# A four-layer graph network on one core: residual state held without its row mean, source passes written in a new order

## The chip, the cores and the metric

The kernel runs on one core of a Trainium2 chip. Each core has five engines with queues of their own: TensorE (PE; its weight loads are listed as PEld), VectorE (DVE), ScalarE (ACT), GpSimd (POOL) and SyncE (SP), which issues direct DMAs. POOL issues the indirect ones, the gathers and scatters. Engines meet through semaphores only, and each engine runs its instructions in the order in which they were written. The metric is device time in microseconds (us): the median of the runs of the kernel before is 5288.51.

## The reference

There are 100,000 nodes with 64 features (D) and 50,000 edges sorted by destination. Four layers follow each other, each with a pre-norm and a residual:

```
h = relu(layernorm(x));  x = x + spmm(spmm(h))                  # hop 0, hop 1: weighted sums over edges
h = relu(layernorm(x));  x = x + gcn(h)                         # (sum of h W over edges and loops) + b
h = relu(layernorm(x));  x = x + relu((h + sum h[src]) W1.T + b1) W2.T + b2
h = relu(layernorm(x));  x = x + mlp([h, sum of messages])      # messages = mlp([h[src], h[dst], edge_attr])
layernorm(x) = (x - mean(x)) / sqrt(var(x) + 1e-5)              # over the 64 features, no scale or shift
```

A layernorm looks only at x minus its row mean, so a row can be held as its centred part and one number, its mean. The last output needs both.

## The kernel before

**Tiles.** One tile is 128 partitions x 14 rows x 64 features (128x896, `W` = 896), so a statistic per row is 128x14. Work runs in pairs of tiles, the lanes or tiles 0 and 1. The nodes make 28 pairs ("dense" steps), the 128x392 edge slots 14 pairs (`STEPS`). The stages, with the start of each in the profile, are preparation, hop 0, hop 1, then from 2250 us the *passes*, and from about 3910 us the *last stage* (edge messages and the node update), and an end.

**The passes** (`passes()`, line 504). Each pass mixes one pair of nodes in the dense layers l1 to l3 (l1 is GCN's norm, l2 the second layer's, l3 the last's) with one pair of edge tiles for the edges' sources. There are 14 passes with *source pass 0* (k=0: 1 written out, 13 in a loop), 2 passes with dense work alone, then 14 with *source pass 1* (k=1: 1 written out, 10 in a loop, 3 written out, the last two of which have no dense work). In k=0 POOL gathers rows of x by edge source into `ga`, 14 indirect DMAs of 128 rows each for a tile; DVE and ACT take mean, square, deviation and write the state `h`; SP stores `ga` to `xs1` and `h` to `ms1` (`source_state`, line 681). In k=1 POOL gathers sums from a table, and PE multiplies by the GCN's weight.

**What sets the order.** Nothing is scheduled at run time: each engine has a function `one_pass` that lists its steps (PE, ACT and DVE each have one), and `Ticks` and `Phase` turn the position of a step in that list into the semaphore value that others wait for. POOL's body for the next pair of edge tiles begins with a wait that the states `xs` and `ms` of the pair before have been stored (`f.kept`), since they are read from the buffers that the gather overwrites and `ga` has one buffer per tile. It then issues the 14 gathers of tile 0 and the 14 of tile 1.

**A norm before.** DVE sums the row (`dense_mean`, L1943; `source_mean`, L2019; last stage L1731), subtracts the mean (`dense_centre`, L1951; `source_centre`, L2023; last stage L1734) into a second buffer (`cc`, `zx` or `xc`), ACT squares it, DVE sums the squares, ACT takes the root, DVE its reciprocal and then the maximum with 0 times that. In the last stage four norms are taken per step: d1 and d2, s3, d3.

**Products.** `by_row` (line 1037) writes 7 rows of 64 or 128 columns into each half of a PSUM buffer `mm`: first the bias over 448, 384 or 512 columns (L1045), then one matmul per block of 128 columns of the transposed tile (L1047).

**The last stage** (`last_pass`) has a step of 92.17 us. Its DVE runs a segmented running sum over rows (`running`, L1772) into `x3`, ACT copies `x3` to `acc` (L1555), and POOL scatters. `agg` is the running sum over messages; L2236 adds the second product of the state `ud`; `take_update` (L2177) adds a half of the update, `u0` or `u1`, to `acc`. `u1`'s last matmuls of a step fall into the next step's start, behind ACT's squares of d3.

Of the kernel before, what the change touches and what calls it, by code (L numbers as in the profile page):

```python
# [5 lines left out]
P = 128  # L6
# [15 lines left out]
HB = G // 2  # L22
ROWS = P * T
# [130 lines left out]
def gnn(nc, x, src, dst, edge_attr, edge_weight, W1g, b1g, W2a, b2a, W2b, b2b, mW1, mb1, mW2, mb2, uW1, ub1,  # L154
        uW2, ub2, out):
    ctx = ExitStack()
    with ctx:
# [33 lines left out]
        wg = sb("wg", [P, P])  # L191
        w2a = sb("w2a", [P, P])
        w2b = sb("w2b", [P, P])
# [64 lines left out]
        first_sq = pair("first_sq", unit)  # L258
        cc = pair("cc", [P, G, 3 * D])
# [25 lines left out]
        norm_c = {"l1": [x3[0], x3[1]], "l2": [ccu[q][0] for q in range(2)], "l3": [ccu[q][0] for q in range(2)]}  # L285
        norm_s = {"l1": [full_tile[:, :, :] for full_tile in first_sq], "l2": [ccu[q][1] for q in range(2)],
                  "l3": [ccu[q][1] for q in range(2)]}
        message = first_sq
        norm_t = {"l1": st[4:6], "l2": st[2:4], "l3": st[2:4]}
        lane_c, lane_s = xc, sq  # L290
# [33 lines left out]
        def cols(ap, c, n=G):  # L324

            return ap[:, bass.ds(c, n)].unsqueeze(2).broadcast_to([P, n, D])

# [99 lines left out]
        class Dense:  # L427
            dve = sem("dense_dve_own")
            centred = Ticks(sem("dense_centred"), [("l2", 0), ("l1", 1), ("l3", 1), ("l1", 0), ("l3", 0), ("l2", 1)],
                            [("l2", 0), ("l3", 1), ("l3", 0)])  # L430
            squared = Ticks(sem("dense_squared"), [("l2", 0), ("l1", 1), ("l3", 1), ("l1", 0), ("l3", 0), ("l2", 1)],
                            [("l2", 0), ("l3", 1), ("l3", 0)])
            variance = Ticks(sem("dense_variance"), [("l2", 0), ("l3", 1), ("l1", 1), ("l1", 0), ("l3", 0), ("l2", 1)],
                             [("l2", 0), ("l3", 1), ("l3", 0)])
            deviation = Ticks(sem("dense_deviation"), [("l2", 0), ("l3", 1), ("l1", 1), ("l1", 0), ("l3", 0), ("l2", 1)],
                              [("l2", 0), ("l3", 1), ("l3", 0)])
            rows = Ticks(sem("dense_rows_ready"), [("h2", 0), ("h3", 1), ("h3", 0), ("h1", 1), ("h1", 0), ("h2", 1)],
                         [("h2", 0), ("h3", 1), ("h3", 0)])
            taken = Ticks(sem("dense_taken"), [("x3", 1), ("x3", 0), ("out", 1), ("x2", 1), ("out", 0), ("x2", 0)],
                          [("x3", 1), ("x3", 0), ("out", 1), ("out", 0)])  # L440
            turned = Ticks(sem("dense_turned"), [("h2", 0), ("h3", 1), ("h3", 0), ("h1", 1), ("h1", 0), ("h2", 1)],
                           [("h2", 0), ("h3", 1), ("h3", 0)])
            copied = Ticks(sem("dense_copied"), [("h2", 0), ("h3", 1), ("h3", 0), ("h1", 1), ("h1", 0), ("h2", 1)],
                           [("h2", 0), ("h3", 1), ("h3", 0)])
            product = Ticks(sem("dense_product"), [("h2", 0), ("even", 1), ("odd", 1), ("even", 0), ("h1", 1), ("odd", 0),
                                                   ("h1", 0), ("h2", 1)],
                            [("h2", 0), ("even", 1), ("odd", 1), ("even", 0), ("odd", 0)])
            hidden = Ticks(sem("dense_hidden"), [("h2", 0), ("even", 1), ("odd", 1), ("even", 0), ("odd", 0), ("h2", 1)],
                           [("h2", 0), ("even", 1), ("odd", 1), ("even", 0), ("odd", 0)])
            second = Ticks(sem("dense_second"), [("h2", 0), ("h3", 1), ("h3", 0), ("h2", 1)],  # L450
                           [("h2", 0), ("h3", 1), ("h3", 0)])
# [23 lines left out]
        for k in range(2):  # L475
# [23 lines left out]
                   early=T_EARLY, n=STEPS)  # L499
        tt.load = [sem(f"t_loaded{b}") for b in range(2)]  # L500
# [57 lines left out]
        def _(sp):  # L558
# [23 lines left out]
            for o, s in ((wg[lo, 0:D], W1g), (wg[hi, D:P], W1g), (w2a[lo, 0:D], W2a), (w2a[hi, D:P], W2a),  # L582
                         (w2b[lo, 0:D], W2b), (w2b[hi, D:P], W2b), (m1[:, :], mW1[0:P, :]), (m2[:, :], mW2),
                         (u1[:, :], uW1), (u1s[lo, 0, :], uW1[0:D, :]), (u1s[hi, 1, :], uW1[0:D, :]),
                         (u2[:, :], uW2)):
                sp.dma_start(o, s).then_inc(s_weights, 16)
            for j in range(4):
                sp.dma_start(m1e[DE * j:DE * j + DE, j, :], mW1[P:P + DE, :]).then_inc(s_weights, 16)
            for j, v in enumerate((b1g, b2b, mb2, ub2)):
                for p in range(3):  # L590
                    sp.dma_start(bias_f[p:p + 1, j, :].rearrange("p (r d) -> p r d", d=D),
                                 v.rearrange("(p r d) -> p r d", p=1, r=1).broadcast_to([1, 512 // D, D])).then_inc(s_weights, 16)
# [88 lines left out]
            def source_state(k, i, b):  # L681
                f, at = sp_[k], bass.ds(ecol(i, b) * D, W)
                after.wait_ge(*f.state_ready.at(i, ("x", b)))
                state, rest = ((ga, xs1), (h, ms1)) if k == 0 else ((xw, xs2), (h, hs2))
# [331 lines left out]
        def _(pe):  # L1016
# [20 lines left out]
            def by_row(o, sources, weights, k, signal, key):  # L1037
# [3 lines left out]
                for n_src, src_ in enumerate(sources):  # L1041
                    for c in range(0, HB * w, 512):
                        n = min(512, HB * w - c)
                        at = 512 * n_src + c
                        nc.tensor.matmul(o[:, at:at + n], rows3[:, :], bias[:, k, 0:n], start=True, stop=False)  # L1045
                        for j in range(c // w, (c + n) // w):
# [3 lines left out]


# [134 lines left out]
            def dense_first(j, q):  # L1186
# [4 lines left out]
                by_row(mm[q], [flat(lane_v[q])], wg[:, :], BG, dn.product, ("h1", q))  # L1191
# [12 lines left out]
            def dense_back(j, n, q):  # L1204
# [3 lines left out]
                if n == "h2":  # L1208
                    pe.wait_ge(*dn.hidden.at(j, ("h2", q)))
                    by_row(mm[q], [flat(lane_z[q])], w2b[:, :], B2, dn.second, (n, q))  # L1210
                else:
                    pe.wait_ge(*dn.hidden.at(j, ("odd", q)))
                    by_row(mm[q], [flat(lane_z[q]), flat(lane_v[q])], u2[:, :], BU, dn.second, (n, q))
# [8 lines left out]
            def source_product(i, b):  # L1222
                f = sp_[1]
                pe.wait_ge(*f.copied.at(i, ("v", b)))
                by_row(tp[b], [flat(vt[b])], wg[:, :], BG, f.product, ("v", b))
# [6 lines left out]
            def one_pass(k, i, first, j, l, between=None):  # L1232
                if k == 1:
                    source_turn(i, 1, first)
                    source_turn(i, 0, first)
                    source_product(i, 0)
                    source_product(i, 1)
# [121 lines left out]
        def _(act):  # L1359
# [112 lines left out]
            def one_pass(k, i, first, j, l, between=None):  # L1472
                if k == 1:
                    source_copy(i, 1)
# [842 lines left out]
```

## Time and profile before

| | |
|---|---|
| Runs shown | 5288.51, 5279.8, 5291.18 us; median 5288.51 |
| Profiled execution | 5290.87 us; its span is 5289.1 us, 68034 instructions |
| Busy share of the span | PE 69%, PEld 55%, DVE 65%, ACT 34%, POOL 65% |
| Mean granted clock of TensorE | 0.752 |
| Passes with source pass 0 | 14 passes, 2250.3 to 3015.6 us |
| Two dense passes between | from 3015.65 us |
| Passes with source pass 1 | first DVE step 3125.37, last but one pass from 3805 us |
| Last stage | steps of 92.17 us from about 3910 to 5228 us |

No engine is busy all the time over the span, so the shares say little: stage by stage other engines wait last. A row of a timeline reads start, duration, engine, line, operation, output <- input, shape; a bracket at its end gives how long the engine had been idle and who ended that. Names carry no buffer numbers there. A window's row gives the busy time of each engine inside it and the mean granted clock (PEclk), on which 0.5 is the lower of TensorE's two levels (1.2 and 2.4 GHz) throughout.

### The profile page before, as it was taken

Reading aid. Unit: us, or ns where it says so; the run is one execution under the profiler, and the core shown is the slowest. Engines: PE = TensorE matmul, PEld = TensorE weight load, DVE = VectorE, ACT = ScalarE, POOL = GpSimd, SP = SyncE. Lnnn points to the kernel's source line nnn. Section 1 sums busy time; section 2 is a strip of 40 time slices with the busy share of each in tenths; the row PEclk is TensorE's granted clock in tenths of the full one; section 3 lists DMA queues with packets and bytes.
Section 4 is the critical chain, followed back from the end, with each engine's and each line's share of the span. In section 5 each row is a group of like instructions: output and inputs, shape, how many; then the busy total and the mean of one; then the engine's idle time right before and its main releaser. Section 6 shows DMA issues by size and latency. Waiting matters only on the chain. (4 is left out here: it accounts for less than half of the span.)

```text
span 5289.1 us, 68034 instructions
## 1 busy us (share of the span) xinstructions
PE 3658.4 (69%) x18258; PEld 2927.2 (55%) x18258; DVE 3415.4 (65%) x7361; ACT 1775.4 (34%) x3984; POOL 3419.2 (65%) x2949
## 2 busy tenths in 40 slices
PE   3766666666289999766666667777537777787874
PEld 2444344444189999644444455555426666666763
DVE  5444344444155555488888869999857777777772
ACT  1533444334111111133333333343314433343441
POOL 2777777777578888755545345665654667676654
PEclk9766666666555555588888888898868888888886
DMA  4233323332344444323323223333332322223220
GB/s 142 42 53 53 53 42 53 53 53 38 78 74 69 69 69 69 40 90 102 106 95 110 81 89 127 128 126 134 129 116 63 103 69 79 93 71 102 63 66 19
DMA packets 323086, 424.92 MB, mean 80 GB/s; under 512 B 206679, under 2 KB 224573, under 8 KB 322428
## 3 DMA queue, kind: packets, MB, share of 16 engines
q1 hardware_dynamic: 146956, 335.86, 18.0%
q0 software_dynamic: 176000, 87.72, 13.5%
q14 instruction: 96, 0.79, 0.0%
q8 instruction: 34, 0.56, 0.0%
HBM read 245.54 MB, written 212.59 MB: 87 GB/s over the span
## 5 line engine op out<-in xcount | busy, mean ns | idle before, releaser
L852 POOL DMA_INDIRECT ga<-table,isl x784 | 841.2, 1073 | 271.8 <-issue 231.4
L889 POOL DMA_INDIRECT hop<-acc,osl x392 | 635.7, 1622 | 194.6 <-issue 130.1
L925 POOL DMA_INDIRECT xu<-acc,osl x392 | 620.3, 1582 | 141.6 <-issue 100.5
L1105 PE MATMUL tp<-us,wide 128*128 128x64 f32 x1568 | 341.1, 421 | 348.4 <-DVE us L1754 348.4
L1105 PEld LDWEIGHTS tp<-us,wide 128*128 128x128 f32 x1568 | 336.6, 332 | 354.9 <-issue 354.9
L988 POOL DMA_INDIRECT out_x<-acc,osl x392 | 427.9, 1091 | 133.8 <-issue 114.7
L852 POOL DMA_INDIRECT ga<-xu,isl x392 | 413.3, 1054 | 139.0 <-issue 116.8
L1157 PE MATMUL tp<-us,wide 128*128 128x64 f32 x1568 | 416.8, 422 | 120.0 <-DVE wide L1913 120.0
L1045 PE MATMUL mm<-bias,rows 128*128 128x512 bf16 (+1 forms) x616 | 246.1, 399 | 323.2 <-ACT zx L1379 195.0
L852 POOL DMA_INDIRECT ga<-in_x,isl x392 | 392.0, 1000 | 119.7 <-issue 93.5
L1120 PE MATMUL tp<-xw,cc 128*128 128x394 f32 x784 | 398.1, 602 | 96.0 <-ACT found L1402 95.7
L1157 PEld LDWEIGHTS tp<-us,wide 128*128 128x128 f32 x1568 | 380.0, 332 | 124.5 <-issue 96.3
L1363 ACT ACTIVATE sq<-xc 128x896 f32<-128x896 f32 x196 | 185.9, 949 | 710.8 <-DVE xc L1734 666.8
L1170 PE MATMUL tp<-acc,wide 128*128 128x64 f32 x1560 | 423.4, 427 | 0.8
L1731 DVE TENSOR_REDUCE st<-ga 128x14 f32<-128x896 f32 x28 | 30.4, 1085 | 591.9 <-DMA ga<-in_x,isl 591.9
L1021 PE MATMUL mm<-ident,wide 128*128 128x128 f32 x1176 | 207.5, 336 | 259.9 <-DVE wide L1976 142.6
L1170 PEld LDWEIGHTS tp<-acc,wide 128*128 128x128 f32 x1560 | 371.9, 328 | 20.7 <-ACT acc L1430 5.8
L1430 ACT ACTIVATE acc<-tp,h 128x64 f32<-128x64 f32 x392 | 102.0, 311 | 724.1 <-PE tp L1170 585.0
L1120 PEld LDWEIGHTS tp<-xw,cc 128*128 128x128 f32 x784 | 137.8, 214 | 341.6 <-ACT found L1402 319.5
L1021 PEld LDWEIGHTS mm<-ident,wide 128*128 128x128 f32 x1176 | 173.8, 176 | 275.3 <-DVE wide L1976 150.1
L1045 PEld LDWEIGHTS mm<-bias,rows 128*128 128x128 bf16 x616 | 73.2, 119 | 435.0 <-ACT zx L1379 223.1
L1772 DVE SCALAR_TENSOR_TENSOR acc<-acc,same,h 128x64 f32<-128x64 f32 x782 | 222.6, 285 | 93.8 <-DVE acc L1772 10.7
(320 smaller groups left out, 8951.2 us busy)
## 6 DMA issues: line engine op xcount, KB each, us to landing
wide<-xu SPq DMA_DIRECT2D x84, 448.0 KB, 3.8
zx<-key_rows SPq DMA_DIRECT2D x28, 896.0 KB, 4.6
out_x<-wide SPq DMA_DIRECT2D x56, 448.0 KB, 2.7
table<-acc SPq DMA_DIRECT2D x56, 448.0 KB, 2.4
xin<-xs SPq DMA_DIRECT2D x56, 448.0 KB, 3.7
wide<-table SPq DMA_DIRECT2D x56, 448.0 KB
xu<-in_x SPq DMA_DIRECT2D x25, 1000.0 KB, 5.5
hop<-zeros SPq DMA_DIRECT2D x1, 12544.0 KB, 35.6
```

What stands on the lines that cost most here:

```text
L852: nc.gpsimd.indirect_dma_start(o[:, g, :], None, table, bass.IndirectOffsetOnAxis(idx[:, g:g + 1], 0)).then_inc(s, 16)
L889: nc.gpsimd.indirect_dma_start(hop, bass.IndirectOffsetOnAxis(osl[b][:, g:g + 1], 0), acc[b][:, g, :], None, bounds_check=hop_max, oob_is_ ...
L925: nc.gpsimd.indirect_dma_start(xu, bass.IndirectOffsetOnAxis(osl[b][:, g:g + 1], 0), acc[b][:, g, :], None, bounds_check=all_max, oob_is_e ...
L988: nc.gpsimd.indirect_dma_start(out, bass.IndirectOffsetOnAxis(osl[b][:, g:g + 1], 0), acc[b][:, g, :], None, bounds_check=nodes_max, oob_i ...
L1021: t = nc.tensor.transpose(o[0:w, j * P:j * P + P], blk, ident[:, :])
L1045: nc.tensor.matmul(o[:, at:at + n], rows3[:, :], bias[:, k, 0:n], start=True, stop=False)
L1105: t = nc.tensor.matmul(o[:, g * D:g * D + D], equal[b][:, c, (g % 2) * P:(g % 2) * P + P], us[b][:, c, :], start=n == 0, stop=n == 1)
L1120: f.key_row.raise_by(nc.tensor.matmul(tp[1][:, at:at + KEYS], reach[:, g * P:g * P + P], key_steps, start=True, stop=True), ("g", b, g))
L1157: t = nc.tensor.matmul(o, equal_run[:, 2 * q + n, mine:mine + P], us[b][:, 2 * q + n, :], start=n == 0, stop=alone and n == 1)
L1170: t = nc.tensor.matmul(o, equal_run[:, c, 2 * P + mine:3 * P + mine], passed[:, c, :], start=False, stop=n == 1)
L1363: f.squared.raise_by(nc.scalar.activation(full(lane_s[q]), full(lane_c[q]), ACT.Square), (n, q))
L1772: ins = V.scalar_tensor_tensor(o(g), prev, factor[:, bass.ds(col + g, 1)], msg(g), ALU.mult, ALU.add)
```

## The change

Five things, all in one edit:

1. The weights `wg` and `w2b` lose the row mean of each 64-wide row, which is put into a 65th column (`C` = 65), and so do the biases `BG` and `B2`. Twelve small DVE operations in the preparation do it. Products with these weights come from a new function `by_pair`: 4 matmuls per half instead of 3.5, of 130 columns instead of 128, and a bias of 455 columns. PSUM then holds for each row the centred part and its mean.
2. Since the sum `x + product` of a centred row and a centred product is centred, the norms l2 and l3 of the dense work, the k=1 source norm, and d2, s3 and d3 of the last stage lose both their row sum and their subtraction. l1, d1 and the k=0 source norm keep both, and centre in place (`ga` of the source pass is stored to `xs1` centred).
3. The nodes' means are carried beside in `mean_row` (128x14), by one small DVE operation after each product; in the last stage four small operations per tile and a scan (`mean_run`) are added.
4. `by_row` of the last dense product (`dense_back` of h3) gets two more matmuls of 448 columns per tile, identity times `mean_row` spread over 64 columns, in fp32.
5. In the last stage ACT no longer copies 128x896 twice per step (L1555) but adds `mean_run`'s column as a bias, 14 instructions of 128x64 per tile (L1595 of the changed kernel).

And the written order of `one_pass` on PE, ACT and DVE is new. First the products, the stores of the source state, and PE's new order:

```diff
+            def by_pair(o, src_, weights, k, signal, key):
+                for s in range(2):
+                    at = 512 * s
+                    nc.tensor.matmul(o[:, at:at + HB * C], rows3[:, :], bias[:, k, 0:HB * C], start=True, stop=False)
+                    for j in range(4 * s, 4 * s + 3):
+                        c = at + (2 * j - s * HB) * C
+                        nc.tensor.matmul(o[:, c:c + 2 * C], src_[:, j * P:j * P + P], weights, start=False, stop=False)
+                    c = at + (1 - s) * 6 * C
+                    t = nc.tensor.matmul(o[:, c:c + C], src_[:, 3 * P:4 * P], weights[:, s * C:s * C + C],
+                                         start=False, stop=True)
...
+                        if means is not None:
+                            spread = means[:, n_src:G:2].unsqueeze(2).broadcast_to([P, HB, D])
+                            nc.tensor.matmul(o[:, at:at + n], ident[:, :], spread, start=False, stop=False)
...
-                by_row(mm[q], [flat(lane_v[q])], wg[:, :], BG, dn.product, ("h1", q))
+                by_pair(mm[q], flat(lane_v[q]), wg[:, :], BG, dn.product, ("h1", q))
...
-                state, rest = ((ga, xs1), (h, ms1)) if k == 0 else ((xw, xs2), (h, hs2))
+                state, rest = ((source_c[0], xs1), (h, ms1)) if k == 0 else ((source_c[1], xs2), (h, hs2))
...
+                dense_wide(l, "h2", 1)
+                dense_back(l, "h2", 1)
+                dense_turn(l, "h2", 0)
...
                 dense_first(j, 0)
-                dense_wide(j, "h2", 1)
-                dense_back(j, "h2", 1)
```

ACT's order, and its part of the last stage:

```diff
+                dense_relu(l, "h2", 1)
...
                 dense_copy(j, "h2", 1)
-                dense_relu(j, "h2", 1)
+                dense_square(j, "l2", 0)
...
-                        tt.acc_ready.raise_by(nc.scalar.copy(flat(acc[b]), flat(x3[b])), ("a", b))
+                        act.sem_inc(s_passed, 1)
+                        for g in range(G):
+                            t = nc.scalar.activation(acc[b][:, g, :], x3[b][:, g, :], ACT.Identity,
+                                                     bias=mean_run[b][:, g:g + 1])
+                        tt.acc_ready.raise_by(t, ("a", b))
```

DVE: the preparation, a sum after a product, the order of a pass, and the last stage:

```diff
+                link(V.tensor_reduce(by_node[:, :, D], own_part, X, ALU.add))
+                link(V.tensor_scalar(by_node[:, :, D], by_node[:, :, D], 1.0 / D, None, ALU.mult))
+                link(V.scalar_tensor_tensor(own_part, mean.broadcast_to([P, n, D]), -1.0, own_part, ALU.mult, ALU.add))
...
-                    ins = V.tensor_tensor(flat(lane_y[q]), flat(lane_y[q]), mm[q][:, 0:W], ALU.add)
+                    V.tensor_tensor(by_half(mean_row[q][:, :]), by_half(mean_row[q][:, :]), mean_part(mm[q]), ALU.add)
+                    ins = V.tensor_tensor(halves(lane_y[q]), halves(lane_y[q]), centred_part(mm[q]), ALU.add)
...
+                if k == 0:
+                    source_mean(own, i, 1)
                 if k == 1:
                     source_sum(own, i, 1)
-                dense_mean(own, l, "l2", 0)
-                dense_mean(own, j, "l1", 1)
+                dense_spread(l, "l2", 0)
+                dense_inverse(own, l, "l2", 0)
+                dense_normal(own, l, "l2", 0)
...
+                if k == 0:
+                    source_mean(own, i, 0)
+                dense_mean(own, j, 1)
...
-                if k is not None:
-                    source_mean(own, k, i, 1)
-                dense_centre(own, l, "l3", 0)
                 if k is not None:
                     source_spread(k, i, 0)
-                    source_centre(own, k, i, 1)
-                    source_inverse(own, k, i, 0)
-                dense_spread(l, "l3", 0)
-                if k is not None:
-                    source_normal(own, k, i, 0, first)
...
                 if k is not None:
                     source_spread(k, i, 1)
+                    source_inverse(own, k, i, 0)
+                    source_normal(own, k, i, 0, first)
+                dense_add(l, "out", 1)
...
-                    hd = layer_norm(own, tt, j, "d2", B2K, [full(xd[b]) for b in B2K], [full(h[b]) for b in B2K],
-                                    [[xm[b]] for b in B2K])
+                    hd = layer_norm(own, tt, j, "d2", B2K, [full(xd[b]) for b in B2K], [full(h[b]) for b in B2K])
...
+                        runs[b] = raised(tt.centred, j, ("d3", b),
+                                         V.tensor_tensor_scan(mean_run[b][:, ::-1], st[b][:, 0, ::-1],
+                                                              mean_row[b][:, ::-1], before, ALU.mult, ALU.add))
```

DVE in the loop of source pass 0, kernel before: `ga` is the gathered tile, `sq` its square, `xc` its centred copy, `h0` the state of tile 0. The row sum of tile 1 stands in the middle of the pass, seven rows of work ahead of the state.

```order
L2019 TENSOR_REDUCE st1<-ga1 128x14
L142 REGISTER_ALU
L1951 SCALAR_TENSOR_TENSOR cc0<-st2,wide 128x896
L2027 ISA
L2028 TENSOR_REDUCE st0<-sq0 128x14
L142 REGISTER_ALU
L2023 SCALAR_TENSOR_TENSOR xc1<-st1,ga1 128x896
L2032 RECIPROCAL st0<-st0 128x14
...
L2045 SCALAR_TENSOR_TENSOR h0<-xc0,st0 128x896
```

The same loop in the changed kernel, from its first row on, and the state write far below:

```order
L2062 TENSOR_REDUCE st1<-ga1 128x14
L1999 ISA
L2000 TENSOR_REDUCE st2<-cc0 128x14
L2005 ISA
L2006 RECIPROCAL st2<-st2 128x14
L143 ISA
L2017 SCALAR_TENSOR_TENSOR wide<-wide,st2 128x896
L2029 ISA
L2030 TENSOR_TENSOR mean_row1<-mean_row1,mm1 128x14
L2031 TENSOR_TENSOR wide<-wide,mm1 128x896
...
L2088 SCALAR_TENSOR_TENSOR h0<-ga0,st0 128x896
```

The row sum of gathered tile 1 moved from the middle to the first place of the pass. From it up to and with the write of `h0` there are 31 instructions of DVE in the changed kernel, 22 with a 128x896 operand and 9 of 128x14.

ACT in the loop of the last stage, kernel before: `zx` is also the buffer `x3` here, `st` the deviations of s3, `vt0` the transposed tile for the update's first half (u0).

```order
L1379 ACTIVATE zx<-mm1,bcol 128x896
L1368 ACTIVATE st0<-st0,eps 128x14
L1368 ACTIVATE st1<-st1,eps 128x14
L1554 REGISTER_ALU
L1555 COPY acc0<-zx 128x896
L1555 COPY acc1<-zx 128x896
L1373 REGISTER_ALU
L1374 COPY vt0<-tp0 128x896
```

The same place in the changed kernel:

```order
L1417 ACTIVATE zx<-mm1,bcol 128x896
L1405 REGISTER_ALU
L1406 ACTIVATE st0<-st0,eps 128x14
L1405 REGISTER_ALU
L1406 ACTIVATE st1<-st1,eps 128x14
L1592 REGISTER_ALU
L1595 ACTIVATE acc0<-zx,mean_run0 128x64 x14
L1595 ACTIVATE acc1<-zx,mean_run1 128x64 x14
L1411 REGISTER_ALU
L1412 COPY vt0<-tp0 128x896
```

Two copies became 28 additions at the same place, still between the deviations of s3 and the copy of `vt0`. The order of POOL's and SP's instructions is unchanged.

## Rows read from the trace of the kernel before

**Rows 1.** Windows: us, busy of each engine with instruction counts, clock, DMA share, GB/s.
```profile
2250.30:3015.60 765.30, 493.99 (x2664) 368.12 (x2663) 666.46 (x1064) 292.01 (x393) 397.88 (x398) 0.86 0.31 99
3125.40:3805.00 679.60, 481.20 (x2759) 380.45 (x2759) 621.63 (x943) 260.28 (x350) 401.97 (x360) 0.88 0.37 126
3910.00:5228.00 1318.00, 1011.04 (x5927) 827.66 (x5928) 961.63 (x1650) 520.23 (x726) 819.48 (x795) 0.84 0.25 77
```

**Rows 2.** Timeline of DVE, source pass 0 and the passes between.
```profile
2250.26 2.08 DVE L1943 TENSOR_REDUCE st<-wide 128x14 f32<-128x896 f32 x2
...
2359.52 2.08 DVE L1943 TENSOR_REDUCE st<-wide 128x14 f32<-128x896 f32 x2
...
2379.62 1.09 DVE L1987 TENSOR_TENSOR wide<-wide,mm 128x896 f32<-128x896 f32 x1 [3.73 <-PE mm L1047]
...
2382.76 1.03 DVE L2019 TENSOR_REDUCE st<-ga 128x14 f32<-128x896 f32 x1
...
2388.30 1.08 DVE L2045 SCALAR_TENSOR_TENSOR h<-xc,st 128x896 f32<-128x896 f32 x1
...
3015.65 1.09 DVE L1943 TENSOR_REDUCE st<-wide 128x14 f32<-128x896 f32 x1
...
3064.29 1.09 DVE L1943 TENSOR_REDUCE st<-wide 128x14 f32<-128x896 f32 x1
```

**Rows 3.** Timeline of POOL, gathers of both source passes.
```profile
2259.64 0.94 POOL L852 DMA_INDIRECT ga<-xu,isl  x1 [0.30 <-issue]
...
2393.43 0.19 POOL L848 COPY isl<-map_idx 128x14 int32 x1 [16.47 <-DMA ms<-h]
...
2431.86 0.94 POOL L852 DMA_INDIRECT ga<-xu,isl  x1 [0.30 <-issue]
...
3808.61 1.04 POOL L848 COPY isl<-ptr_i 128x14 int32 x1 [5.17 <-DVE us L2001]
...
3846.45 0.94 POOL L852 DMA_INDIRECT ga<-table,isl  x1 [0.30 <-issue]
```

**Rows 4.** Timeline of DVE, source pass 1.
```profile
3125.37 1.09 DVE L2001 TENSOR_TENSOR us<-hin,ga 128x896 f32<-128x896 f32 x1 [9.50 <-DMA hin<-ms]
...
3805.01 1.09 DVE L2001 TENSOR_TENSOR us<-hin,ga 128x896 f32<-128x896 f32 x1
...
3807.26 1.08 DVE L2001 TENSOR_TENSOR us<-hin,ga 128x896 f32<-128x896 f32 x1
...
3848.95 1.09 DVE L2001 TENSOR_TENSOR us<-hin,ga 128x896 f32<-128x896 f32 x1 [11.77 <-DMA ga<-table,isl]
```

**Rows 5.** Lines by form: count, busy, mean ns, idle before.
```profile
L2036 DVE TENSOR_TENSOR st<-st,dis_s 128x14 f32<-128x14 f32 x28 | 4.9, 174 | 6.8 <-DVE st L2032 6.7
L1430 ACT ACTIVATE acc<-tp,h 128x64 f32<-128x64 f32 x392 | 102.0, 311 | 724.1 <-PE tp L1170 585.0 <-PE tp L1157 95.0 <-DMA xu<-acc,osl 41.1
```

**Rows 6.** Timeline of PE, last stage: products of the update and of messages.
```profile
4526.06 0.56 PE L1045 MATMUL mm<-bias,rows 128*128 128x448 bf16 x1 [9.37 <-ACT zx L1379]
4526.41 3.09 PE L1047 MATMUL mm<-u,zx 128*128 128x64 f32 x14
...
4543.79 1.67 PE L1047 MATMUL mm<-m,zx 128*128 128x64 f32 x14
```

**Rows 7.** Timeline of DVE, one step of the last stage.
```profile
4520.06 2.07 DVE L1731 TENSOR_REDUCE st<-zx 128x14 f32<-128x896 f32 x2
...
4556.04 0.28 DVE L1772 SCALAR_TENSOR_TENSOR cc<-cc,cont,first_sq 128x64 f32<-128x64 f32 x1 [3.00 <-ACT first_sq L1518]
...
4595.89 1.09 DVE L2236 TENSOR_TENSOR wide<-wide,mm 128x896 f32<-128x896 f32 x1 [1.28 <-PE mm L1047]
...
4612.23 2.07 DVE L1731 TENSOR_REDUCE st<-zx 128x14 f32<-128x896 f32 x2
```

**Rows 8.** Timeline of ACT in the same step.
```profile
4591.29 1.77 ACT L1555 COPY acc<-zx 128x896 f32<-128x896 f32 x2
...
4596.65 1.72 ACT L1374 COPY vt<-tp 128x896 f32<-128x896 f32 x2 [3.60 <-PE tp L1021]
```

## What the change is predicted to do

> **What bounds the kernel now.** I read the windows of the three stages that the change touches first [rows 1], then DVE's and POOL's timelines inside one pass of each kind [rows 2 to 4], the lines by form for the prices of small operations [rows 5], and last the timelines of PE, DVE and ACT in one step of the last stage [rows 6 to 8].
>
> In [rows 1] the reader is to see that DVE is the fullest engine of the passes (666.46 of 765.30 us, 621.63 of 679.60) and nobody is full in the last stage (PE 1011 of 1318, DVE 962). So work taken from DVE should shorten the passes, unless something else closes a cycle. [Rows 2, 3] show what that could be. POOL waits 16.47 us for the store of the state `ms<-h`, then gathers two tiles from 2393.43 to 2432.80 (the last issue starts at 2431.86 and takes 0.94): 39.4 us. A k=0 pass lasts 765.4 / 14 = 54.7 us (2250.26 to 3015.65). The gather for the next pass cannot begin before this pass's state is written, and this pass's state needs the row sum of both gathered tiles to have been passed on DVE's queue. That is a closed cycle: row sum of tile 1 at 2382.76, state written at 2388.30 + 1.08 = 2389.38 (6.6 us), POOL starts at 2393.43 (4.05), gathers (39.4), landing. The landing is read from [rows 3, 4], where the last issue ends at 3846.45 + 0.94 = 3847.39 and the waiting DVE starts at 3848.95: 1.56 us. Sum 6.6 + 4.05 + 39.4 + 1.6 = 51.7, just below 54.7: before, the cycle hides behind DVE.
>
> **Source pass 0 in the loop.** The change puts the row sum of tile 1 first in the pass and makes the state the 31st instruction from it, where before it was the 8th. By [rows 2] a row sum costs 2.08 / 2 = 1.04 us; a 128x14 operation costs 0.17 [rows 5]. So from the first row sum to the written state DVE needs at least 22 x 1.04 + 9 x 0.17 = 24.5 us. On top come waits for PE and ACT inside this stretch; the nearest row is the 3.73 us that the addition L1987 waited for a product [rows 2]. I take 2.5, since DVE now comes to it later: 27 us, bounds 24.5 and 30. Nothing of this stretch can be done ahead, as DVE's queue is in order and its head waits for the gather. The cycle is then 27 + 4.05 + 39.4 + 1.56 = 72.0 us (bounds 69.5 and 75). The pass's remaining work, some 49 us in all (54.7 less 8 x 1.04 for the dropped sums and subtractions, plus 0.7 for four small ones, plus some 2 for two more matmuls per tile in PE's chain), fits inside, so the cycle is the period: 13 periods x (72.0 - 54.7) = +225 us. Queued behind the waiting head are all dense steps of the pass, and through them PE, ACT and the dense loads and stores.
>
> Around it: the first pass waits for the first gather, 2259.64 + 0.94 + 1.56 = 2262.1 in place of 2250.3, +12. The last pass is not followed by a gather and takes 49 in place of 54.7, -5.
>
> **The other parts.**
> - Preparation: 12 linked small operations ahead of the weights' use. At 0.17 us and some wait for each other, 5 us; bounds 0 (hidden behind loads) and 9.
> - The two dense passes between, 48.6 us for the first (3015.65 to 3064.29 [rows 2]): each loses 8 x 1.04 and gains 4 x 0.17 on DVE, with a part of it in PE's way: -6 each, -12.
> - Source pass 1: 3125.37 to 3805.01 are 12 passes of 56.6 us [rows 4]. A loop pass loses 12 instructions of 1.04 and gains four small ones: 56.6 - 11.8 = 45 if DVE were all. But here too POOL waits, for the second sum: that sum now ends 6.9 us after the first began (six large operations at 1.08, two small), POOL starts 0.27 later (3808.61 against 3807.26 + 1.08 = 3808.34 [rows 3, 4]), gathers 39.2 and lands in 1.56: 48.0. I take 49: 12 x (49 - 56.6) = -91, bounds -110 and -55. Two written-out passes without the whole of the dense work: -4.
> - Last stage: a step is 4612.23 - 4520.06 = 92.17 us [rows 7]. The row sum and subtraction of d3 stood ahead of ACT's squares and these ahead of ACT's relu for u1: the u1 product begins at 4526.06, 6.0 after the row sum, with PE idle for 9.37 [rows 6, 7]. Now the square follows the running sum at once: about 2.5, -3.5 per step. From the running sum at 4556.04 to the addition at 4595.89 eight more such instructions go, 8.3 us, but most of them lay beside chains of PE and ACT, and what is won there runs into the next item; I take -2. Together -5.5 (bounds -3 and -8), x 14 = -77 (bounds -112 and -42).
> - ACT's 28 additions: the nearest row, a 128x64 instruction with a column as its operand, takes 311 ns alone and 102.0 / 392 = 0.26 us in a row of them [rows 5]: 7.3 to 8.7 us in place of 1.77 [rows 8]. ACT waited 3.60 us before the copy for u0 at 4596.65, and the additions may begin as much earlier as s3's deviations do, two row sums and two subtractions, 4.2 us. 3.60 + 4.2 covers the 5.5 to 6.9 that are added. I cost them at no more than what they have taken from the 8.3 above; without that cover they cost 3.4 a step (rival D).
> - The Trainium skill, "ScalarE: Activation LUTs", "What ACT_TABLE_LOAD costs", puts an instruction with a column as its bias at about 280 ns plus 0.833 ns per element, less 93 ns back to back: an estimate by that page is 240 ns for 64 columns, 6.7 us for 28. By it the sum would come out at about 5324 in place of 5342, as a step would keep some 1.3 us more; the row (0.26 us) is dearer, and I go by the row.
> - Two more matmuls of 448 columns in fp32 for each last dense product: no row of this form; the bias over 448 columns in bf16 took 0.56 at the lower clock [rows 6], a 14-matmul product 3.09. Between 0.5 and 3 us for a tile; it is on the way to the last addition of a pass, where DVE has other work, and counted in the 49 above.
>
> **Sum.** +5 +12 +225 -5 -12 -91 -4 -77 = +53. The profiled execution took 5290.87 (the median of the runs is 2.4 lower), so 5290.87 + 53 = 5344; less the 2.4 it is 5342. With each term between its bounds, mostly independent, the forecast's own range is 5285 to 5400.
>
> **Rivals.**
> *A, the gathers keep up (faster).* If the wait at the head of the pass did not exist, a k=0 pass would take 49: 14 x (49 - 54.7) = -80 in place of +232, 5342 - 312 = 5030. For it: POOL is idle 16.47 us in each pass, so it has the time. Against it: the idle time lies before the state's store and so cannot be used; the store and the gather together would have to take less than 49 - 27 = 22 us, where [rows 2, 3] show 45. Chance 0.08.
> *B, TensorE's clock (a little faster).* The u1 product took 3.09 us for 14 matmuls at 4526.41 after 9.37 us idle, and the same form 1.67 at 4543.79 [rows 6]: the lower and the higher of two levels. If shorter waits keep it at the higher one in the last stage, two such tiles give 2 x (3.09 - 1.67) = 2.8, the biases ahead of them and other products at a low level about 2 more: 5 x 14 = -70, 5272. For it: the idle time before u1 falls by 3.5. Against it: 6 of idle remain, and the mean of the stage is 0.84 already [rows 1]. Chance 0.12. In the Trainium skill, "TensorE: Matmul & The Clock Gate", "What's actually happening", the throttled level is the default and activity releases it; the two rows agree with that (3.09 after a wait, 1.67 within a run of products).
> *C, the gains of source pass 1 and the last stage are larger.* At their bounds (-114 and -112) they give 5342 - 20 - 35 = 5287, and with the k=0 cycle at 69.5 it is 5255: no gain or a small one. Chance 0.10.
> *D, ACT's additions decide the last stage (slower still).* If they can start only where the copies did, 4591.29 + 8.7 = 4600.0 against 4596.65: +3.4 a step, +48 in place of -77, 5467. It decides as soon as the deviations of s3 are not earlier by more than 2. For it: 28 instructions stand ahead of a copy that PE waits for. Against it: four DVE instructions ahead of those deviations go. Chance 0.08. The Trainium skill, "ScalarE: Activation LUTs", "Rules for kernel authors", sends additions to VectorE and not ScalarE; no run here shows it as yet.
>
> **How the numbers follow.** Forecast 0.62, A 0.08, B 0.12, C 0.10, D 0.08. The predicted time is the forecast's, 5342. 5255 to 5420 holds the forecast, C and B; outside lie A, D and little else. A run tells differences from 0.2%, or 10.6 us, so faster means below 5278: A, half of B, half of C and a few hundredths of the forecast, 0.22; same 0.10; slower 0.68.
>
> **What would show it.** In the changed trace: DVE idle at L2062 in each k=0 pass, released by the gather's DMA (about 20 us), a period there near 72 (wrong if under 60); POOL's copy of the next indices about 31 us after that row sum; k=1 periods near 49, with POOL idle a few us; last-stage steps near 86.7 with L1595 at 7 to 9 us and the u0 copy behind it; PE's first matmul of u1 at most 3 us after the running sums. If the k=0 period is below 55, the cycle that carries the forecast is misread and the time will be below 5100.

## The result and the profile after

The changed kernel took 5351.78 us (median of 4 runs, 5344.18 to 5353.78) against 5286.82 for the kernel before (4 runs): a ratio of 1.0122, 95% interval 1.0104 to 1.0139, so 65 us slower; 5342 had been forecast. Its profiled execution has a span of 5350.1 us, 61.0 more than before. By stretches of that span:

| stretch | before | after | difference | forecast |
|---|---|---|---|---|
| up to DVE's first step of source pass 0 (L1943, after L2062) | 2250.26 | 2268.37 | +18.1 | +17 |
| 13 periods of source pass 0 | 710.7 | 934.0 | +223.3 | +225 |
| its last pass and the two dense passes | 164.4 | 152.2 | -12.2 | -17 |
| 12 periods of source pass 1 | 679.6 | 611.0 | -68.6 | -91 |
| from there to the end | 1484.1 | 1384.4 | -99.7 | -81 |

Before, each number is the difference of two rows of [rows 2, 4], with 765.4 / 14 = 54.67 for a period (so 164.4 is 3125.37 - 3015.65 + 54.67); after, of the rows below. The last stretch ends with the span.

DVE's timeline in source pass 0 of the changed kernel (start, duration, instruction; in brackets the idle time before it and who ended it), where L2062 is the row sum of gathered tile 1 and L2088 writes the state of tile 0:

```profile
2268.37 1.09 DVE L2062 TENSOR_REDUCE st<-ga 128x14 f32<-128x896 f32 x1 [14.60 <-DMA ga<-xu,isl]
...
2339.93 1.09 DVE L2062 TENSOR_REDUCE st<-ga 128x14 f32<-128x896 f32 x1 [23.71 <-DMA ga<-xu,isl]
...
2367.32 1.09 DVE L2088 SCALAR_TENSOR_TENSOR h<-ga,st 128x896 f32<-128x896 f32 x1 [0.24 <-DVE st L2079]
...
2412.24 1.09 DVE L2062 TENSOR_REDUCE st<-ga 128x14 f32<-128x896 f32 x1 [22.50 <-DMA ga<-xu,isl]
...
3202.41 1.09 DVE L2062 TENSOR_REDUCE st<-ga 128x14 f32<-128x896 f32 x1 [22.46 <-DMA ga<-xu,isl]
```

POOL's timeline in the same pass, then in a pass of source pass 1:

```profile
2372.57 0.19 POOL L867 COPY isl<-map_idx 128x14 int32 x1 [34.20 <-DMA ms<-h]
...
2409.72 0.94 POOL L871 DMA_INDIRECT ga<-xu,isl  x1 [0.30 <-issue]
...
3463.38 1.13 POOL L867 COPY isl<-ptr_i 128x14 int32 x1 [10.16 <-DVE us L2045]
...
3503.18 0.94 POOL L871 DMA_INDIRECT ga<-table,isl  x1 [0.30 <-issue]
```

The reader is to see one closed circle. Row sum at 2339.93, state written at 2368.41, POOL released by its store at 2372.57, last gather issued at 2410.66, next row sum at 2412.24: 28.48 + 4.16 + 38.09 + 1.58 = 72.31. DVE stands idle for 22.5 of these, POOL for 34.2, and the two together only for the 1.6 in which the last gather lands: each waits while the other works, where before only POOL waited for the other, 16.47 [rows 3]. The windows of the three stages (busy times of PE, PEld, DVE, ACT and POOL, then the clock) show that work did go: DVE has 527 us in 13 periods of source pass 0, where 14 had 666 [rows 1].

```profile
2268.40:3202.40 934.00, 522.74 (x2678) 387.18 (x2678) 527.02 (x936) 258.98 (x364) 365.23 (x390) 0.76 0.24 77
3354.70:3965.70 611.00, 503.55 (x2993) 399.98 (x2993) 495.47 (x848) 253.13 (x349) 370.97 (x360) 0.91 0.42 141
4057.60:5288.00 1230.40, 993.62 (x6087) 807.06 (x6087) 807.82 (x1623) 589.33 (x1090) 800.60 (x803) 0.88 0.28 84
```

DVE in source pass 1 of the changed kernel; L2045 is the sum with a gathered tile, of which there are two in a pass:

```profile
3354.65 1.09 DVE L2045 TENSOR_TENSOR us<-hin,ga 128x896 f32<-128x896 f32 x1 [9.33 <-DMA hin<-ms]
...
3456.20 1.09 DVE L2045 TENSOR_TENSOR us<-hin,ga 128x896 f32<-128x896 f32 x1 [3.18 <-DMA ga<-table,isl]
...
3462.03 1.08 DVE L2045 TENSOR_TENSOR us<-hin,ga 128x896 f32<-128x896 f32 x1
...
3507.11 1.09 DVE L2045 TENSOR_TENSOR us<-hin,ga 128x896 f32<-128x896 f32 x1 [3.19 <-DMA ga<-table,isl]
...
3965.69 1.09 DVE L2045 TENSOR_TENSOR us<-hin,ga 128x896 f32<-128x896 f32 x1 [6.71 <-DMA ga<-table,isl]
```

The same circle closes here, from the first sum over the second (ended 6.91 later), POOL's start (0.27) and the gathers to the next first sum (43.73): 50.9 us, as 611.0 / 12. And one step of the last stage, DVE first (L1781 is the row sum of d1, L2212 a half of the update, L1818 a running sum), then ACT, then PE (first of the update's products, `vt,u`, then u1):

```profile
4554.90 1.08 DVE L1781 TENSOR_REDUCE st<-wide 128x14 f32<-128x896 f32 x1 [0.67 <-DVE acc L2212]
...
4621.86 0.62 DVE L2212 TENSOR_TENSOR acc<-acc,mm 128x448 f32<-128x448 f32 x1 [2.89 <-PE mm L1069]
...
4624.19 5.75 DVE L1818 SCALAR_TENSOR_TENSOR zx<-zx,more,wide 128x64 f32<-128x64 f32 x14
...
4640.25 1.08 DVE L1781 TENSOR_REDUCE st<-wide 128x14 f32<-128x896 f32 x1 [0.67 <-DVE acc L2212]
```
```profile
4600.34 1.91 ACT L1412 COPY vt<-tp 128x896 f32<-128x896 f32 x2 [4.30 <-PE tp L1040]
...
4606.01 6.78 ACT L1595 ACTIVATE acc<-zx,mean_run 128x64 f32<-128x64 f32 x28
4612.69 1.69 ACT L1412 COPY vt<-tp 128x896 f32<-128x896 f32 x2
```
```profile
4613.63 4.97 PE L1047 MATMUL mm<-vt,u 128*128 128x512 f32 x8 [2.92 <-ACT vt L1412]
...
4632.24 0.55 PE L1064 MATMUL mm<-bias,rows 128*128 128x448 bf16 x1 [5.66 <-ACT zx L1417]
4632.59 3.08 PE L1069 MATMUL mm<-u,zx 128*128 128x64 f32 x14
```

The step is 85.35 us, 6.8 less than before [rows 7]. The 28 additions take 6.78, and the copy for u0 follows them without a gap, where before ACT had waited 3.60 for TensorE [rows 8]. Now TensorE waits for that copy, 2.92.

### The profile page after: what moved, and what is told of

It is laid out like the page before. It is cut to its first block, busy times and chain, and to the rows that moved or that the text cites. A ratio compares the mean times of both kernels' runs of the same rounds, so it can differ in the third digit from the quotient of the medians.

```text
span 5350.1 us, 69672 instructions
## 1 busy us (share of the span) xinstructions
PE 3736.0 (70%) x18930; PEld 2980.0 (56%) x18930; DVE 3014.9 (56%) x7177; ACT 1824.0 (34%) x4348; POOL 3337.2 (62%) x2949
## 4 chain that ended last, share of the span: by engine, by line
POOL 29%; issue 21%; PE 18%; DVE 11%; DMA 11%; ACT 4%; DVEq 1%; POOLq 0%; SPq 0%; ACTq 0%
POOL ga L871 17%; POOL hop L908 7%; DMA hop<-acc,osl 7%; PE mm L1047 5%; POOL xu L944 4%; PE mm L1069 4%; PE tp L1040 2%; DVE cc L1818 2%; ACT acc L1595 2%; PE tp L1205 2%; PE mm L1051 2%; PE tp L1192 2%; DVE zx L1818 1%; DMA xu<-acc,osl 1%; DVE st L2000 1%
## 5 line engine op out<-in xcount | busy, mean ns | idle before, releaser
L871 POOL DMA_INDIRECT ga<-table,isl x784 | 810.1, 1033 | 271.9 <-issue 231.5
L871 POOL DMA_INDIRECT ga<-xu,isl x392 | 387.9, 989 | 139.0 <-issue 116.9
L1781 DVE TENSOR_REDUCE st<-ga 128x14 f32<-128x896 f32 x28 | 30.4, 1085 | 591.3 <-DMA ga<-in_x,isl 591.3
L1818 DVE SCALAR_TENSOR_TENSOR acc<-acc,same,h 128x64 f32<-128x64 f32 x782 | 222.8, 285 | 93.9 <-DVE acc L1818 10.4
L1069 PEld LDWEIGHTS mm<-u,zx 128*128 128x128 f32 x1568 | 231.2, 224 | 22.3 <-issue 21.0
L1495 ACT COPY cc<-mm 128x896 f32<-128x896 f32 x168 | 151.3, 901 | 268.6 <-PE mm L1040 268.6
```

Of the source, the lines that this page charges most:

```text
L871: nc.gpsimd.indirect_dma_start(o[:, g, :], None, table, bass.IndirectOffsetOnAxis(idx[:, g:g + 1], 0)).then_inc(s, 16)
L1069: t = nc.tensor.matmul(o[:, at - c + j * w:at - c + j * w + w], src_[:, j * P:j * P + P], weights, start=False, stop=j == (c + n) // w - 1)
L1818: ins = V.scalar_tensor_tensor(o(g), prev, factor[:, bass.ds(col + g, 1)], msg(g), ALU.mult, ALU.add)
```

## The experiments

The kernel before took 5290.19 and 5289.72 us (medians) beside the experiments and 5286.82 beside the changed kernel, so a difference from the changed kernel can be some 3 us off.

**The row sum, taken back.** Is the length of source pass 0 the circle, or the new order on PE and ACT with its added matmuls? The first step of DVE's pass goes back ahead of its subtraction:

```diff
-                if k == 0:
-                    source_mean(own, i, 1)
...
                 if k == 0:
+                    source_mean(own, i, 1)
                     source_centre(own, i, 1)
```

> The changed kernel with one step of DVE moved: in the passes with source pass 0 the row sum of gathered tile 1 stands directly ahead of its subtraction again, not at the head of the pass. Theory (closed cycle from that row sum over the written state, its store and the gather): from the row sum to the state only 7.4 us are left (1.2 for the row sum and 6.2 as measured from the subtraction at 2362.22 to the end of the state at 2368.41), so the cycle is 7.4 + 43.8 = 51.2 and DVE's own 49.8 a pass is next; period 51 to 53 in place of 71.85, the first pass no longer waits 14.6 at its head: 5352 - 13 x 19.5 - 12 = about 5085 (5060 to 5110). Source pass 1 and the last stage as in the changed kernel. Rival (the passes are long for another reason, PE's two more matmuls per tile or the new order of PE and ACT): period 65 or more, 5270 to 5350.

Measured: 5082.39 us, 0.9610 of the kernel before (0.9594 to 0.9626). DVE's timeline, row sum, state and next row sum:

```profile
2328.45 1.09 DVE L2062 TENSOR_REDUCE st<-ga 128x14 f32<-128x896 f32 x1 [6.07 <-DMA ga<-xu,isl]
...
2334.66 1.09 DVE L2088 SCALAR_TENSOR_TENSOR h<-ga,st 128x896 f32<-128x896 f32 x1 [0.24 <-DVE st L2079]
...
2380.12 1.09 DVE L2062 TENSOR_REDUCE st<-ga 128x14 f32<-128x896 f32 x1 [3.60 <-DMA ga<-xu,isl]
```

7.3 us from row sum to state, a period of 51.7. One step of DVE, moved, is worth 269 us; without it the change would have been 208 faster than the kernel before. The rival falls.

**The row sum alone, in the kernel before.** There it becomes the first step of the pass:

```diff
+                if k == 0:
+                    source_mean(own, k, i, 1)
...
-                if k is not None:
+                if k == 1:
                     source_mean(own, k, i, 1)
```

> The kernel before with one step of DVE moved: in the passes with source pass 0 the row sum of gathered tile 1 goes to the head of the pass; nothing else of the change. Theory: head to written state is 29.9 us there (2359.52 to 2389.38), the cycle 29.9 + 4.05 + 39.4 + 1.6 = 75 in place of a period of 54.7: +13 x 20.3 = +264, first pass +12: about 5560 (5520 to 5590), all of it idle time of DVE at that row sum. Rival (the gather can start ahead of the state, or the new PE order is what lengthens the passes): 5290, period 55.

Measured: 5546.42 us in one run, 256 more than the kernel before on the same chip. Its DVE:

```profile
2336.06 1.09 DVE L2019 TENSOR_REDUCE st<-ga 128x14 f32<-128x896 f32 x1 [20.41 <-DMA ga<-xu,isl]
...
2365.19 1.08 DVE L2045 SCALAR_TENSOR_TENSOR h<-xc,st 128x896 f32<-128x896 f32 x1
...
2410.46 1.09 DVE L2019 TENSOR_REDUCE st<-ga 128x14 f32<-128x896 f32 x1 [17.36 <-DMA ga<-xu,isl]
```

The same wait appears in a kernel that has nothing else of the change. So the order does it, and not the centred state.

**Source pass 1: the two sums together.** The table's largest miss is -68.6 for -91. If POOL's start after the second sum bounds that stage, an earlier second sum must shorten it.

```diff
                 if k == 1:
                     source_sum(own, i, 1)
+                    source_sum(own, i, 0)
...
                 dense_add(l, "x3", 1)
                 if k == 1:
-                    source_sum(own, i, 0)
                     source_scale(own, i, 0)
```

> The changed kernel with one step of DVE moved: in source pass 1 the sum of gathered tile 0 follows that of tile 1 directly, six operations earlier. Theory (that stage is bound by the gathers too, which start after the second sum): the second sum ends 2.2 instead of 6.9 us after the first began, the cycle falls from 50.9 to 46.2, and DVE's own 47.5 becomes the bound: period 47.5 to 49, 12 x -2 to -3.4 = -24 to -41, about 5320. Rival (DVE or PE bounds it, POOL's wait is slack): no change, 5352 within 6, or a little slower as scaling and the products of the source start no earlier.

Measured: 5310.16 us, 42 less than the changed kernel. Both sums now form one row, with no wait ahead of them:

```profile
3403.63 2.09 DVE L2045 TENSOR_TENSOR us<-hin,ga 128x896 f32<-128x896 f32 x2
...
3451.15 2.09 DVE L2045 TENSOR_TENSOR us<-hin,ga 128x896 f32<-128x896 f32 x2
```

The period is 47.5. The gathers had bounded the stage; now the sums no longer wait for them.

**Last stage: plain copies.** This one leaves out the means in what is scattered.

```diff
-                        for g in range(G):
-                            t = nc.scalar.activation(acc[b][:, g, :], x3[b][:, g, :], ACT.Identity,
-                                                     bias=mean_run[b][:, g:g + 1])
-                        tt.acc_ready.raise_by(t, ("a", b))
+                        tt.acc_ready.raise_by(nc.scalar.copy(flat(acc[b]), flat(x3[b])), ("a", b))
```

> The changed kernel with ACT's 28 additions per step of the last stage replaced by the two copies of 128x896 of the kernel before, so the output lacks the nodes' means. Theory (the additions lie mostly beside other work): the copy for u0 starts up to 5.0 us earlier (6.78 less 1.77), of which DVE's wait of 2.9 at the first half of the update is what can go: 0 to -2.9 a step, about -1.5 x 14 = -21, 5330. Rival (ACT's additions decide the step): the whole 5.0 goes, -70, 5282. Second rival (POOL's scatters or DVE set the step): no change.

Measured: 5306.82 us, 45 less, between theory and rival. ACT, then DVE's step:

```profile
4604.37 1.77 ACT L1593 COPY acc<-zx 128x896 f32<-128x896 f32 x2
4608.35 1.72 ACT L1412 COPY vt<-tp 128x896 f32<-128x896 f32 x2 [2.21 <-PE tp L1040]
```
```profile
4634.34 2.08 DVE L1777 TENSOR_REDUCE st<-wide 128x14 f32<-128x896 f32 x2 [0.67 <-DVE acc L2208]
...
4716.25 2.08 DVE L1777 TENSOR_REDUCE st<-wide 128x14 f32<-128x896 f32 x2 [0.67 <-DVE acc L2208]
```

The step is 81.9. Of the 5.0 us that the additions add (6.78 - 1.77), 2.21 fit into ACT's wait for TensorE, so the copy for u0 comes 2.7 later with them: 6.68 us after their start (4612.69 - 4606.01) instead of 3.98 after that of the copies. Yet the step is 3.5 longer, and TensorE's product behind the copy for u0 shows why. In the run with plain copies it reads:

```profile
4609.31 3.27 PE L1047 MATMUL mm<-vt,u 128*128 128x512 f32 x8 [0.23 <-ACT vt L1412]
```

In the changed kernel it takes 4.97, behind a wait of 2.92. The windows over the two products, the changed kernel first, have a granted clock of 0.66 and 1.00, so with the additions part of the product ran at the lower level:

```profile
4613.63:4618.60 4.97, 4.97 (x10) 2.36 (x11) 3.37 (x12) 1.75 (x2) 3.28 (x5) 0.66 1.02 341
```
```profile
4609.31:4612.58 3.27, 3.27 (x10) 1.73 (x11) 2.82 (x10) 1.77 (x2) 2.64 (x3) 1.00 0.45 123
```

In the changed kernel twelve of the thirteen products for u0 in this place take 4.9 to 5.0; the first takes 3.27 behind the same wait. The later copy (2.7) and the lower clock (1.7) make 4.4; the part of the step ahead of the additions is 0.8 shorter than in the run with plain copies (50.7 for 51.5), for a reason that was not traced. My -21 was too small: I had bounded the gain by DVE's wait of 2.9 at L2212, but the second half of the update also waited.

**Last stage: the additions of tile 0 moved into ACT's wait.** `add_means(b)` is the 14 additions of a tile with their wait and signal; nothing is left out.

```diff
                     ln_stds(tt, j, B2K, "d2")
+                    if i is not None:
+                        add_means(0)
                     copy(tt, j, "ud")
...
                     for b in B2K:
+                        if b or not more_steps:
+                            add_means(b)
```

> The changed kernel with one step of ACT moved: in the last stage the 14 additions of tile 0 stand before the copy for the product ud, where ACT waited 4.30 us for TensorE, and only those of tile 1 stay behind the deviations of s3. Nothing is left out. Theory (the additions cost the 3.5 us a step that the run with plain copies won, because the copy for u0 stands behind them on ACT's queue): the 3.4 us of tile 0 go into the wait, those of tile 1 end at about 3.4 after the deviations, where the copy for u0 still waits for TensorE: step 82 to 83 in place of 85.4, 14 x -3 = -42, about 5310 (5300 to 5330). Rival (the 3.5 came from the smaller amount of work on ACT, or from POOL's scatters): step above 84.5, 5340 or more.

Measured: 5303.82 us, 48 less than the changed kernel. ACT and DVE:

```profile
4584.94 3.45 ACT L1563 ACTIVATE acc<-zx,mean_run 128x64 f32<-128x64 f32 x14
4588.93 1.71 ACT L1412 COPY vt<-tp 128x896 f32<-128x896 f32 x2 [0.54 <-PE tp L1040]
```
```profile
4614.91 2.08 DVE L1785 TENSOR_REDUCE st<-wide 128x14 f32<-128x896 f32 x2 [0.67 <-DVE acc L2216]
...
4696.87 2.08 DVE L1785 TENSOR_REDUCE st<-wide 128x14 f32<-128x896 f32 x2 [0.67 <-DVE acc L2216]
```

The step is 82.0 with all 28 additions kept, and the product for u0 takes 3.27 again, behind a wait of 0.23:

```profile
4589.88 3.27 PE L1047 MATMUL mm<-vt,u 128*128 128x512 f32 x8 [0.23 <-ACT vt L1412]
```

So it was their place on ACT's queue and not their amount, and POOL's scatters do not hold the step at 85.

**Source pass 0: tile 0 early.** On top of the first experiment, DVE and ACT finish tile 0 before they look at tile 1:

```diff
                 dense_spread(j, "l1", 0)
+                if k == 0:
+                    source_spread(k, i, 0)
                 dense_inverse(own, l, "l3", 0)
                 dense_normal(own, l, "l3", 0)
...
                 if k == 0:
+                    source_inverse(own, k, i, 0)
+                    source_normal(own, k, i, 0, first)
                     source_mean(own, i, 1)
```

(its subtraction, square and root are moved ahead of that likewise)

> The kernel of e1_mean_late with the chain of gathered tile 0 ahead of tile 1's row sum in source pass 0: subtraction, square, root and state of tile 0 are written some 8 us earlier in the pass. Theory (the period of 51.7 there is still the closed cycle, DVE waiting 3.6 a pass at the row sum of tile 1): tile 0's store and gather begin earlier, the wait at the row sum goes, and DVE's own 48 to 49 bounds: 13 x -2.5 = -33, about 5050 (5035 to 5065). Rival (what waits is the exchange with PE and ACT, and moving the state earlier only adds waits for ACT's root): 5080 or slower.

Measured: 5044.91 us, 37 less than the first experiment. The grouped line of the row sums, with their idle time over all 28, for the changed kernel, the first experiment and this one:

```profile
L2062 DVE TENSOR_REDUCE st<-ga 128x14 f32<-128x896 f32 x28 | 30.3, 1082 | 311.0 <-DMA ga<-xu,isl 311.0
```
```profile
L2062 DVE TENSOR_REDUCE st<-ga 128x14 f32<-128x896 f32 x28 | 30.3, 1083 | 51.6 <-DMA ga<-xu,isl 51.6
```
```profile
L2066 DVE TENSOR_REDUCE st<-ga 128x14 f32<-128x896 f32 x28 | 30.2, 1079 | 3.1 <-DMA ga<-xu,isl 3.1
```

311, 52, 3 us: the circle is open.

**All four moves.** The edits of e7 (with that of e1 in it), e3 and e6 in one kernel.

> The changed kernel with the moves of e3_sums_together, e6_adds_split and e7_tile0_early together; nothing is left out. If the stages are independent, the sum of their gains: 5352 - 270 (row sum late) - 33 (tile 0 early) - 42 (sums together) - 42 (additions split) = about 4965 (4945 to 4990), 6% below the kernel before. Rival (the stages share a resource, or the shorter source pass 1 gets its waits elsewhere): 5000 or more.

Measured: 4952.42 us, 0.9359 of the kernel before (0.9346 to 0.9372), 399 less than the changed kernel, where the sum of the single gains is 307 + 42 + 48 = 397. The stages are independent.

**All moves, without the matmuls that spread the means** (the last dense product's output lacks the means):

```diff
-                    by_row(mm[q], [flat(lane_z[q]), flat(lane_v[q])], u2[:, :], BU, dn.second, (n, q), mean_row[q])
+                    by_row(mm[q], [flat(lane_z[q]), flat(lane_v[q])], u2[:, :], BU, dn.second, (n, q))
```

> The kernel of e8_all without the two matmuls of 448 columns per tile that spread the nodes' means in the last dense product, so that this output lacks the means. Theory (they lie beside DVE's work, as the prediction had it): 4 x 0.54 = 2.2 us less of TensorE a pass, no gain in the passes beyond 0.3 each: within 10 of e8_all. Rival (with the gather cycle gone, TensorE's chain to the last addition sets the pass): up to 28 x 2.2 = 60 faster.

Measured: 4917.93 us, 34 less; the theory falls. DVE's wait at the last addition, with them and without:

```profile
L2044 DVE TENSOR_TENSOR wide<-wide,mm 128x896 f32<-128x896 f32 x56 | 60.7, 1084 | 39.6 <-PE mm L1069 39.0
```
```profile
L2044 DVE TENSOR_TENSOR wide<-wide,mm 128x896 f32<-128x896 f32 x56 | 60.4, 1078 | 13.6 <-PE mm L1069 12.9 <-issue 0.4
```

This wait is 26 us shorter; where the rest of the 34 went was not traced. They are paid in a kernel whose gathers keep up; what they cost in the changed kernel itself, where DVE idles 22 us a pass, was not tried.

## Why the prediction was right

- **The closed cycle** was named with its terms: 27 + 4.05 + 39.4 + 1.56 = 72.0; measured 28.48 + 4.16 + 38.09 + 1.58 = 72.31 in the period shown, 71.85 on the mean. That it agrees so closely is luck in part: the way to the state was 1.5 longer (DVE's waits in it sum to 4.5 where 2.5 had been taken), the gathers 1.3 shorter. The first and second experiment show the cause from both sides. Rival A is out: POOL's 16.47 us could not be used, and they became 34.2.
- **Preparation and first gather**: +18.1 for +17.
- **Source pass 1** is the term that was mis-sized, -68.6 for -91. The mechanism was right (third experiment), but the gather was priced from a pass of the tail: from the first index copy to the next first sum 3848.95 - 3808.61 = 40.3 there [rows 3, 4], with 40.8 taken in the sum, and 3507.11 - 3463.38 = 43.7 in a usual pass of the loop. Half of the difference is issuing, 40.7 to the end of the last issue for 39.2, and half a later landing, 3507.11 - 3504.12 = 3.0 for 1.56. The row came from a pass without dense work. The loop of the kernel before would have shown the longer gathers, 3402.53 - 3358.78 = 43.8 to the end of the last issue against 38.8 in the tail:

```profile
3358.78 2.80 POOL L848 COPY isl<-ptr_i 128x14 int32 x1 [11.22 <-DVE us L2001]
...
3400.83 1.70 POOL L852 DMA_INDIRECT ga<-table,isl  x1 [0.30 <-issue]
```

That the dense loads and stores beside them (DMA share 0.42) lengthen the gathers is argued, not tested.
- **The last stage** was right in the sum (-6.8 a step for -5.5) and wrong in its parts. Without the additions the step is 6.8 + 3.5 = 10.3 shorter, and the additions took 3.5 back. Of the 10.3, the part at u1 came as forecast: from the end of the running sum to the u1 product 2.3 us (4632.24 - 4629.94) in place of 6.0, -3.7 for -3.5. The rest, 6.6, had been put at 2; how much of it is DVE's dropped work and how much TensorE's clock (0.84 to 0.88 over the stage) was not separated. The sentence that failed is "3.60 + 4.2 covers the 5.5 to 6.9 that are added": the deviations come earlier, but TensorE's transposes for u0 come earlier with them. From the start of the copies to the copy for u0 there were 5.36 us before (4596.65 - 4591.29 [rows 8]) and 3.98 in the run with plain copies (4608.35 - 4604.37); 6.78 does not fit into that. The copy comes 2.7 later, and the product behind it loses 1.7 more at the lower clock, a cost that the prediction did not have. The gain of the removed work was put 4.8 too low, the cost of the additions 3.5 too low, and the two nearly cancel.
- **The sum** is near by luck too: source pass 1 gave 22 us less than forecast, the stretch to the end 19 more, and the two nearly cancel. Rival C needed both gains to be larger.
- **The additions' price**: 6.78 / 28 = 0.24 us, where the nearest row gave 0.26. The Trainium skill, "ScalarE: Activation LUTs", "What ACT_TABLE_LOAD costs", led to an estimate of 6.7, and the trace agrees with it (6.78). The Trainium skill, "ScalarE: Activation LUTs", "Rules for kernel authors", sends additions to VectorE, which would be a remedy for their amount. No run here tried that; the run that kept them on ACT and only split them won the 3.5 back.
- **Rival B** is out at the product that it named: behind a wait of 5.66 instead of 9.37 the u1 product still took 3.08 [rows 6]. The clock did move elsewhere: down at u0's product, up on the mean of the stage.
- **Rival D** has its mechanism (the copy stood behind the additions) at the price it named, 3.4 against 3.5 measured, but not its result, as the rest of the step gained 10.3. The equal price is chance: its 3.4 was ACT's lateness alone, without the clock.
- **The added matmuls** had been put between 0.5 and 3 us a tile and beside DVE's work. The grouped line of the changed kernel (shortest, median and longest in ns) gives 2 x 0.54 a tile:

```profile
L1067 PE MATMUL mm<-mean_row,ident x224: 539/539/951, 2291.9 to 3951.4; 128*128 128x448 f32 x112
```

With the gathers out of the way they cost 34 us, so "it is on the way to the last addition of a pass, where DVE has other work" does not hold in the faster kernel. In the changed one it holds in the 13 periods of source pass 0, where DVE waits 3.0 us at that addition in all. In the last of those passes and the two dense ones it waits 14.5, for 3.2 before, and they gained 12.2 us where 17 was forecast; no run tests whether the one is the cause of the other.

## What to carry to other kernels

When steps are reordered, look for the resource that goes around in a circle (buffer, store, gather, first use) and add up the circle from its first use to its release: an instruction that waits for a transfer belongs next to the one that frees that transfer's buffer, however little it costs itself. Work taken off the busiest engine counts only where no such circle is as long as the pass. And put an addition that only has to be done by a certain point into the same engine's wait, not ahead of what another engine waits for.

## What the runs showed of the hardware

- A row of 28 gathers and their landing took 43.0 to 45.2 us from the first index copy in the loop of source pass 1, beside dense loads and stores, and 40.3 in a pass without dense work of the kernel before.
- A wait of 2.92 us that ACT's additions put ahead of a product of TensorE went with a granted clock of 0.66 over that product and 1.7 us more of time (4.97 against 3.27); behind 0.23 us the clock was 1.00. One product of thirteen kept 3.27 behind the same wait.
- TensorE's granted clock in source pass 0 fell from 0.86 [rows 1] to 0.76 with the waits of 22 us, and in the kernel with all moves it was 0.91 over its passes with source pass 0:

```profile
2262.00:2951.00 689.00, 525.20 (x2882) 395.77 (x2883) 570.16 (x1008) 280.72 (x392) 398.47 (x398) 0.91 0.34 111
```
